# Last rows of a graph kernel by five register-addressed DMAs, a filler moved up, and output chunks finished one by one

### What does this kernel compute?

```python
# layer 0
e = (edge_feat @ We1 + be1) @ We2 + be2            # 53125 x 128
msg = relu(e + x[src])
pooled = segment_sum(msg, dst)
h = (1 + eps) * x + pooled
h = bn(relu(bn1(h @ Wm1 + bm1)) @ Wm2 + bm2)
x = layernorm(x + h)
# layer 1
aggr = segment_sum(x[src], dst)
x = layernorm(x + (x @ W1.T + b1) + (aggr @ W2.T + b2))
```

### What was edited?

The last tile (5 rows) is no longer gathered by GpSimd. SP loads the five source indices into registers, and starts five DMAs of one row each once the buffer is free; VectorE waits for five completions there in place of one. The indices come by one more small DMA at the start. In `late_pe` six pairs of products (18 matmuls) are put ahead of `node_y(LAST - 1)`. VectorE and ScalarE now finish chunk i before they begin chunk i + 1.

```diff
--- before.py
+++ after.py
@@ -19,6 +19,7 @@
 GEDGES = GROUP * P
 GROUPS = -(-EDGES // GEDGES)
 TILES = GROUPS * GROUP
+LAST_ROWS = EDGES - (TILES - 1) * P
 BUFS = 4
 BLOCK = 128
 BLOCKS = -(-NODES // BLOCK)
@@ -377,6 +378,7 @@
         bases = sb("bases", [1, TILES], I32)
         idx = sb("idx", [P, TILES], I32)
         ident = sb("ident", [P, P])
+        ends = sb("ends", [1, LAST_ROWS], I32)
 
         flag_loads = sem("flag_loads")
         key_loads = sem("key_loads")
@@ -399,6 +401,7 @@
         wc_done = sem("wc_done")
 
         idx_first = sem("idx_first")
+        ends_in = sem("ends_in")
         idx_rest = sem("idx_rest")
         efd_in = [sem(f"efd_in{k}") for k in range(2)]
         ef_hi = sem("ef_hi")
@@ -829,12 +832,22 @@
                              ef_p[:, k, part, :]).then_inc(ef_in[k], 16)
 
         def gather(pool, u):
-            for j in range(GROUP):
+            for j in range(GROUP if u < GROUPS - 1 else GROUP - 1):
                 t = u * GROUP + j
                 n = min(P, EDGES - t * P)
                 pool.indirect_dma_start(gathered_tile(u, j)[0:n, :], None, x,
                                         bass.IndirectOffsetOnAxis(idx[0:n, t:t + 1], 0))\
                     .then_inc(gathered[u % RING] if u < GROUPS - 1 else end_rows[j], 16)
+
+        def last_rows(sp):
+
+            row_of = nc.values_load_multi_w_load_instructions(
+                ends[0:1, 0:LAST_ROWS], engines=[sp.engine], min_val=0, max_val=NODES - 1,
+                skip_runtime_bounds_check_because="they are sources, which are nodes")[1]
+            sp.wait_ge(p_done, group_ahead(GROUPS - 1) + 1)
+            for i in range(LAST_ROWS):
+                sp.dma_start(gathered_tile(GROUPS - 1, GROUP - 1)[i:i + 1, :], x[bass.ds(row_of[i], 1), :])\
+                    .then_inc(end_rows[GROUP - 1], 16)
 
         def edges_sp(sp):
             loads_at = {max(s - AHEAD, 0): q for q, s in enumerate(NODE_SLOT)}
@@ -853,7 +866,9 @@
                     efd_load(sp, h + 2)
                 nodes_until(done, 2 * h - 2)
                 done = 2 * h - 2
-            nodes_until(done, SLOTS)
+            nodes_until(done, GROUPS - 2)
+            last_rows(sp)
+            nodes_until(max(done, GROUPS - 2), SLOTS)
 
         def edges_pool(pool):
             pool.wait_ge(idx_rest, 16)
@@ -1054,7 +1069,7 @@
                                             gathered_rows(u), ALU.add).then_inc(sum_done, 1)
                 else:
                     for j in range(GROUP):
-                        dve.wait_ge(end_rows[j], 16)
+                        dve.wait_ge(end_rows[j], 16 if j < GROUP - 1 else 16 * LAST_ROWS)
                         nc.vector.tensor_tensor(gathered_tile(u, j), psE[:, j * D:(j + 1) * D], gathered_tile(u, j),
                                                 ALU.add).then_inc(end_sum, 1)
                 if u + 1 < GROUPS:
@@ -1124,6 +1139,7 @@
                         n -= 1
 
             pe.wait_ge(lo_done, LAST - 1)
+            some(6, LAST - 1)
             node_y(pe, LAST - 1)
             pe.wait_ge(added, GROUPS)
             pe.wait_ge(copied, TILES)
@@ -1210,9 +1226,7 @@
         def outputs_dve(dve):
             for i in range(CHUNKS):
                 output_front(dve, i)
-                if i:
-                    output_back(dve, i - 1)
-            output_back(dve, CHUNKS - 1)
+                output_back(dve, i)
 
         def output_std(act, i):
             m, k = part(ORDER[i])
@@ -1236,9 +1250,7 @@
         def outputs_act(act):
             for i in range(CHUNKS):
                 output_std(act, i)
-                if i:
-                    output_norm(act, i - 1)
-            output_norm(act, CHUNKS - 1)
+                output_norm(act, i)
 
         def output_store(sp, i):
             c = ORDER[i]
@@ -1268,12 +1280,15 @@
             for h in range(2):
                 efd_load(sp, h)
             sp.dma_start(idx[:, RING * GROUP:], src_t[:, RING * GROUP:]).then_inc(idx_rest, 16)
+            sp.dma_start(ends[:, :], src_t[0:LAST_ROWS, TILES - 1:TILES].rearrange("p c -> c p"),
+                         allow_slow_non_contiguous=True).then_inc(ends_in, 16)
             for to, of in ((dst_i, dst_t), (base_t, first.to_broadcast([P, TILES])), (bases[:, :], first)):
                 sp.dma_start(to, of).then_inc(key_loads, 16)
             sp.dma_start(hT[:, 0:ROWS], xT).then_inc(h_loaded, 16)
             sp.dma_start(wf[:, :], wfix).then_inc(loads, 16)
             for h in range(2):
                 ef_stack(sp, h)
+            sp.wait_ge(ends_in, 16)
             f = the_flag(sp)
             with sp.If(f > 0):
                 general_sp(sp, 0)
```

### Where does the old version spend its time?

The page is one execution under the profiler, slowest core; times in us unless marked ns, Lnnn a source line. Parts: engine busy times, 40 slices in busy tenths (PEclk is TensorE's granted clock), DMA queues, the critical chain, the costliest instruction groups (busy, mean ns, idle before and its releaser), DMA issues.

```text
span 568.1 us, 15671 instructions
## 1 busy us (share of the span) xinstructions
PE 473.3 (83%) x4912; PEld 384.3 (68%) x4912; DVE 443.3 (78%) x1717; ACT 327.1 (58%) x817; POOL 395.0 (70%) x423
## 2 busy tenths in 40 slices
PE   1387899888788888899878899889889889999894
PEld 0355677666576676687766677767667778777794
DVE  4499899898688768779778778887788886898462
ACT  1076677676466656556656556656566555665353
POOL 6777777777777777777777777777777777776000
PEclk9999999999698979888999888989999979999898
DMA  7623333333323333223333323333232332322022
GB/s 247 165 70 85 88 96 85 91 95 78 92 76 86 84 81 84 80 78 89 87 86 80 90 78 81 86 82 88 78 95 74 87 87 71 96 79 63 1 59 58
DMA packets 74341, 49.07 MB, mean 86 GB/s; under 512 B 53474, under 2 KB 67229, under 8 KB 74125
## 3 DMA queue, kind: packets, MB, share of 16 engines
q0 software_dynamic: 13312, 27.23, 17.1%
q1 hardware_dynamic: 60941, 20.77, 14.8%
HBM read 36.12 MB, written 1.60 MB: 66 GB/s over the span
## 4 chain that ended last, share of the span: by engine, by line
POOL 60%; issue 21%; PE 11%; DVE 3%; ACT 2%; DMA 1%; SPq 1%; POOLq 0%; DVEq 0%; ACTq 0%
POOL work L835 47%; POOL AT L835 13%; PE ps L870 7%; PE ps L927 1%; ACT AT L1083 1%; PE ps L943 1%; SPq L828 1%; PE ps L649 1%; DMA work<-in_x,idx 1%; DVE work L1019 1%; PE ps L914 0%; ACT rT L641 0%; PE ps L631 0%; DVE work L1053 0%; DVE work L1009 0%
## 5 line engine op out<-in xcount | busy, mean ns | idle before, releaser
L835 POOL DMA_INDIRECT work<-in_x,idx x336 | 318.4, 948 | 103.7 <-issue 101.5
L1083 ACT CAST AT<-ps 128x350 f32 x416 | 196.8, 473 | 69.4 <-ACT AT L1083 32.9
L943 PE MATMUL ps<-work 128*128 128x350 f16 x584 | 145.2, 325 | 21.4 <-ACT AT L1083 12.8
L1019 DVE TENSOR_SCALAR work<-ps,work 128x350 f16<-128x350 f16 x416 | 136.7, 393 | 1.1 <-issue 1.1
L870 PE MATMUL ps<-AT 128*128 128x128 bf16 (+1 forms) x1575 | 118.0, 229 | 0.4 <-DVE AT L722 0.4
L870 PEld LDWEIGHTS ps<-AT 128*128 128x128 f16 (+1 forms) x1575 | 101.1, 103 | 3.4 <-DVE AT L722 0.6
L914 PE MATMUL ps<-wc,work 99*128 99x128 bf16 x872 | 72.1, 232 | 31.8 <-DVE work L1053 15.1
L927 PE MATMUL ps<-work 128*128 128x39 f32 x672 | 92.1, 287 | 7.3 <-issue 5.9
L927 PEld LDWEIGHTS ps<-work 128*128 128x128 f32 x672 | 84.7, 198 | 18.2 <-issue 14.6
L1053 DVE TENSOR_TENSOR work<-ps,work 128x512 f32<-128x512 f32 x83 | 57.2, 689 | 49.2 <-DMA work<-in_x,idx 46.4
L835 POOL DMA_INDIRECT AT<-in_x,idx x80 | 75.5, 944 | 24.4 <-issue 24.1
(11 more groups left out here) (122 smaller groups left out, 432.3 us busy)
## 6 DMA issues: line engine op xcount, KB each, us to landing
work<-work SPq DMA_DIRECT2D x312, 32.0 KB
work<-in_x,idx POOLq DMA_INDIRECT x336, 2.4
work<-in_efT SPq DMA_DIRECT2D x52, 64.0 KB
hT<-in_xT SPq DMA_DIRECT2D x1, 1600.0 KB, 10.3
xb<-in_x SPq DMA_DIRECT2D x25, 64.0 KB
out<-work SPq DMA_DIRECT2D x6, 256.0 KB
AT<-in_x,idx POOLq DMA_INDIRECT x80
AT<-in_rows SPq DMA_DIRECT2D x1, 512.0 KB, 3.9
```

The costliest lines, as they stand in the source:

```text
L835: pool.indirect_dma_start(gathered_tile(u, j)[0:n, :], None, x, bass.IndirectOffsetOnAxis(idx[0:n, t:t + 1], 0))\
L943: mm = nc.tensor.matmul(psA[j % 2], own[j], mv[:, u % 2, j, :], start=True, stop=False, skip_group_check=True)
L1019: nc.vector.tensor_scalar(mv[:, k, j, :], iota_ps[:, 0:CCOLS], m_key[:, t:t + 1], None, ALU.is_equal).then_inc(mv_done, 1)
L1083: nc.scalar.copy(AT[:, :, bass.ds(base[j], CWIN)], psA[j % 2].rearrange("p (a w) -> p a w", w=CWIN)).then_inc(copied, 1)
```

### How long did it take before?

| | before |
|---|---|
| median of 3 runs | 571.07 us (571.04 to 571.57) |
| the profiled execution | 569.88 us, span 568.1 us |
| busy | PE 83%, DVE 78%, POOL 70%, ACT 58% |
| chain that ended last | POOL 60%, issue 21%, PE 11% |
| gathers (POOL, L835) | 416, 0.95 us each, 0.30 us of issue between two; median 2.4 us from issue to landing |
| last products on TensorE (L870) | 405, from 536.99 to 560.1 us |
| last store issued (SP) | 563.38 us |

### What happened to the run time?

Change in run time: -0.67%.

The kernel takes 567.04 us after the change (median of 4 runs, 566.93 to 567.98), 571.06 us before (median of 4, 570.28 to 571.57): a ratio of 0.9933, 95% interval 0.9915 to 0.9952, or 4.0 us less. The profiled execution after took 566.93 us with a span of 565.1 us, 3.0 us less than the span before.

The account below looks back on a forecast made before the run. Gathers pace the kernel until the last 48 us; TensorE's final run sets the end. Gains of 0.1 + 1.0 + 0.9 + 1.2 = 3.2 us, less 0.2 us overrun: 571.07 - 3.0 = 568.1 us, range 566.9 to 569.8.

Parts of the forecast that it names:

- the shorter final run: TensorE's last run of products, which sets the end: 18 matmuls moved into the idle stretch make it 1.03 us shorter.
- the clock: TensorE behind the idle stretch: if the filled stretch keeps the granted clock at 1.00, not 0.50, about 0.9 us more goes.
- the output order: End of the kernel: with chunk 5 finished early, only its fifth activation, reciprocal and shift are left, 1.2 us earlier.
- an overrun of 0.2 us: TensorE's idle stretch: filler matmuls overrun into the node chain, taking 0.2 us off the gain.
- the part with the last rows: End of the edge loop: taking the last gather away gives 0 to 0.2 us, entered in the sum as 0.1.
- The prediction's way to the other side: Half-clock matmuls push the last node chain back 0.8 us, SP's loads delay first groups 2 us: near 572.5 us; slower 0.02.
- The extra round trip between VectorE and ScalarE per chunk: Output chunks: about 0.3 us per chunk, delaying only earlier chunks, whose sums are spaced 2 to 6 us.
- The last gather: End of the edge loop: rows land near 525.4 us, just in time; the chain passes over TensorE's sums of the group before.
- no gather but the last moves: Edge loop before the last 48 us: gathers pace the kernel, one every 1.25 us on POOL, and stay put.
- what might cost 2 us: Start of the kernel: SP's new loads and register reads delay the first groups by 2 us or so.

### Why was the prediction right, and where it missed?

The kernel took 567.04 us where 568.1 was forecast, within the range of 566.9 to 569.8, and it is faster (the interval of the ratio, 0.9915 to 0.9952, leaves out 1), as was given 0.90. Three of the four parts (the shorter final run, the clock, the output order) came out with the mechanism that was forecast. The clock gave 0.3 us more than its term and the order 0.1 us less, an overrun of 0.2 us did not come, and the part with the last rows went with some 0.6 us where 0.1 was given. Together these misses are 0.9 of the 1.1 us between forecast and measurement. All the large ones lie on one side, so the forecast was not saved by errors that cancel, but it came close to the lower end of its range.

**The main cause** of the 4.0 us is the 1.2 us in which TensorE waited for a relu just ahead of the last two node blocks. With the stretch filled by 18 matmuls of the final run and nothing else changed, the kernel took 569.07 us against 570.92 (ratio 0.9965, 0.9952 to 0.9979). Filling it does two things. The 18 matmuls leave the final run of products, which sets the end: from its start to the addition of the last chunk it took 22.16 us in place of 23.18, 1.02 us less. And TensorE's clock no longer falls: with the stretch idle the granted clock went to 0.50 (1.2 GHz) behind it in all five profiles (of the kernel before, and of the kernels with only the new output order, only the last rows by SP, only the small load of their indices, or the last rows by SP with that load later), with the stretch filled it stayed at 1.00 (2.4 GHz) in all three (of the kernel after, the kernel with the filler alone, and one whose stretch is filled with products whose result is thrown away). That last kernel moved no work and still took 569.20 us against 570.92 (ratio 0.9966, 0.9953 to 0.9980), so the clock is worth something by itself. That moving the 18 matmuls is worth 1.02 us more is read from the traces; the medians of these two kernels, 0.1 us apart over five and six executions, do not show it. The Trainium skill, "TensorE: Matmul & The Clock Gate", section "What's actually happening", says that the clock is gated by how busy the engine has lately been; at this place the traces agree, with 0.50 after 1.2 us without a matmul and 1.00 where 18 matmuls stand there. But an idle stretch of this length does not always bring the clock down. In the trace of the kernel before TensorE stood idle for 1 us or more 17 other times between 24 us and this stretch, and behind ten of them the clock stayed at 1.00 for at least 5.5 us, as here (windows: us, busy time of PE, PEld, DVE, ACT, POOL, then the granted clock):

```profile
420.15:421.70 1.55, 0.00 (x1) 0.01 (x1) 0.75 (x2) 0.03 (x1) 1.07 (x2) 1.00 0.38 94
421.70:427.20 5.50, 4.94 (x61) 4.25 (x62) 4.76 (x19) 3.98 (x11) 4.15 (x5) 1.00 0.39 99
```

What decides it was not tested.

**The clock's term, forecast at 0.9 us, was mis-sized.** It was read from one profile, and the two profiles do differ by 0.93 us between the last sums (TensorE's sums of the last group's messages) and the final run (11.29 and 10.36 us). But the five kernels with the idle stretch took 11.29, 11.36, 12.56, 11.44 and 11.31 us there, the three with the filled one 10.36, 10.36 and 10.35. The loss is 0.9 to 2.2 us and 1.2 us on average, with one profile for each kernel; it was 2.2 us where the clock fell in the idle stretch already. About 0.1 us of it is not the clock: the first matmul behind the relu comes 2.19 to 2.20 us after the start of the last sums with the filler and 2.27 to 2.29 us without it.

**The filler's overrun, forecast to cost 0.2 us, did not happen.** The 18 matmuls took 1.19 us from 526.79 us and ended at 527.98; the first matmul behind the relu started at 528.10 us, 2.20 us after the start of the last sums, where it was 2.29 us in the kernel before. The forecast that the final run gets 1.03 us shorter was right (1.02 us). The prediction's way to the other side, in which the 18 matmuls run at half clock for 2 us and the kernel ends near 572.5 us, does not add up from its own terms: 571.07 + 0.8 + 2 us, less the 1.03 us of the final run and the 1.2 us of the order, which nothing there takes away, is 571.6 us. Neither of its conditions came: the 18 matmuls ran at 1.00, and the new loads delayed nothing (below).

**The output order, forecast at 1.2 us, gave 1.1.** From the last chunk's addition to the end of the last activation it took 2.04 us in place of 3.15, since chunk 5 was normalised before chunk 6's moments came. With this part alone the kernel took 569.62 us against 570.92 (ratio 0.9978, 0.9967 to 0.9989). The extra round trip between VectorE and ScalarE per chunk cost nothing, as forecast: VectorE still stood 1.60 us idle before the last chunk's addition, which came 23.17 us after the start of the final run with this part alone, against 23.18 us in the kernel before.

**The last gather was off the path, as forecast, but its part of the change was worth more than the 0.1 us given to it.** In the kernel before, VectorE's additions of the last group ran from 524.93 to 525.81 us without a gap, and with the gather gone they still followed the addition of the group before by the same 4.37 us. What was mis-sized is the term of 0.1 us: the prediction held that no gather but the last moves, and looked at this part only at the end of the loop over the edges. The part alone (five DMAs by SP for the last tile, and a small load of their indices at the start) took 570.33 us against 570.92 (ratio 0.9987, 0.9977 to 0.9996). The small load alone, with the last tile still gathered, took 570.42 us against 571.02 (0.9984, 0.9972 to 0.9996). The part with that load placed behind the other loads took 570.52 us (0.9991, 0.9978 to 1.0005), which is not clear of no change, but not clear of the other two either. So the gain does not need the gather taken away: the load with the gather kept measures the same. The small load takes SP 0.82 us to issue and so starts the load of x transposed 0.86 us later (8.23 us in place of 7.37), which the prediction had named as what might cost 2 us; it cost nothing.

Where the 0.6 us come from stays open. Gathers between 13 and 18 us that took 1.08 to 1.34 us in place of 0.94 were rarer in the three profiles with the load ahead of the others, by 0.4 us in sum on average. But the lead does not last to the end: the gather of the tile before the last started at 522.19 us with the load alone, at 522.10 us with the load late and at 521.72 us in the kernel before. All three kernels with the load, but without the filler and the new order, are 0.5 to 0.6 us faster in their medians, and the upper ends of the two intervals that leave out 1 are both 0.9996.

The sum with the sizes as measured: 1.2 (clock) + 1.0 (final run) + 1.1 (order) + 0.6 (last rows, cause open) = 3.9 us, against 4.0 between the medians. The first three are read from traces. By medians alone the three parts, each made by itself, add up to 1.85 (filler) + 1.30 (order) + 0.59 (last rows) = 3.7 us. The two profiles show 3.0 us, because the profiled execution of the kernel before (569.88 us) was among its fastest; the time of the loop over the edges varies between executions, and the last sums started anywhere between 525.70 and 528.31 us in the kernels whose code ahead of them is the same.

### What carries over to other kernels?

A wait of TensorE costs more than its own length when the clock falls behind it: look at the granted clock of the few microseconds after each gap on the critical chain, since it does not fall behind every one. Fill the gap with work that is due later anyway; where the clock would have fallen, it counts twice. In a tail of chunks, software pipelining of the steps has a price at the last chunk (1.1 us here): where the chunks arrive further apart than one takes, finish each at once. And a part of a change that should do nothing is worth a run by itself: here it measured 0.6 us, and a small load at its start measured the same without the rest.

### What did the runs show of the hardware?

- The idle stretch of 1.2 us of TensorE ahead of the last two node blocks was followed by a fall of the granted clock to 0.50 in all five profiles that have it. Where it fell differed: in the kernel before the clock was still 1.00 up to 529.5 us, 1.5 us after the end of the idle stretch; with the last rows alone the mean over the idle stretch itself was 0.83 already. Elsewhere in the kernel before, the clock stayed at 1.00 behind ten of 17 idle stretches of 1 us or more, one of them 1.55 us long.
- Four f32 matmuls of the node layer took 1.22 us at a granted clock of 0.50 and 0.71 us at 1.00.
- SP issued the five DMAs with addresses from registers in 1.96 us, 0.39 us each, no slower than most of its loads at the start (0.41 to 0.43 us); the load of five scattered 4-byte words took 0.82 us to issue.
- Gathers on GpSimd, 0.94 us each as a rule, took 1.08 to 1.34 us in one to three places of each profile between 13 and 18 us, while the first large loads of SP were under way. That the loads are the cause is not shown: in five of the eight profiles one gather between 46 and 49 us took 1.34 or 1.35 us too.
